# A two-layer recurrent kernel: root, rounding and biases of the last stage redistributed over the engines, two weight chunks loaded earlier

## The edit

- The inverse root of variance plus epsilon was nine small VectorE operations (a bit trick and two refinements). Now GpSimd takes the power -0.5 of the 128x4 tile.
- A rounding was two operations, adding a large constant in float32 and taking it away. Now the value plus 1536 is written as float16, and the constant is taken away in the copy that follows the transpose.
- Scaling the first product (ScalarE) and adding its bias b1 (GpSimd) become one VectorE operation out of PSUM.
- The second bias b2 was added by GpSimd to the residual. Now it is one more matmul of stage 1 (one for each quad), so that it lies in x1 already; a DMA copies x1 into the residual, and the copy that feeds the recurrence takes b2 off again.
- The first two weight chunks are loaded ahead of the large loads.
- Two short loads bring b2 and the recurrence's bias rows into the bias tile, whose preparation waits for them.

```diff
 # sync engine
+            load_weights(0)
+            load_weights(1)
             sp.dma_start(xt_sb[:, first:TOKENS], x_t[:, first:TOKENS]).then_inc(gru_x, 16)
             sp.dma_start(res[:, :, :], x_tok.rearrange("q (i n) -> q i n", i=QUADS)).then_inc(res_in, 16)
             sp.dma_start(we2_sb[:, :], we2).then_inc(exp_in, 16)
...
-            for c in range(QUADS):
-                if c >= 2:
-                    sp.wait_ge(w1_lo, c - 1)
-                sp.dma_start(w_stage[c % 2][:, 0:W_CHUNK], we1[:, c * W_CHUNK:(c + 1) * W_CHUNK])\
-                  .then_inc(w1_in[c % 2], 16)
+            sp.dma_start(b2_col[:, :], b2.rearrange("a n -> n a")).then_inc(l1_in, 16)
+            for c in range(2, QUADS):
+                sp.wait_ge(w1_lo, c - 1)
+                load_weights(c)
...
+            def keep(m):
+                sp.wait_ge(x1_ready, 2 * m + 2)
+                sp.dma_start(res[:, ds(2 * m, 2), :], x1[:, :, :]).then_inc(x1_kept, 16)
 # GpSimd, last stage
-            for m in range(-1, PAIRS + 2):
+            pool.wait_ge(consts, 12)
+            for m in range(-1, PAIRS + 3):
                 if 2 <= m < PAIRS - 3:
                     collect(m + 3, 0)
-                if m + 1 < PAIRS:
-                    pool.wait_ge(x1_ready, 2 * (m + 2))
-                    pool.tensor_tensor(res[:, 2 * (m + 1):2 * (m + 2), :], x1[:, :, :],
-                                       b2_sb[:, :].unsqueeze(1).to_broadcast([P, 2, D]), ALU.add).then_inc(x1_kept, 1)
+                if m >= 1:
+                    pool.wait_ge(var_ready, m)
+                    pool.tensor_tensor(rsq[:, :], var_e[:, :], minus_half[:, :], ALU.pow).then_inc(rsq_ready, 1)
                 if m < 2:
                     collect(m + 3, 0)
-                if 0 <= m - 2 < PAIRS:
-                    for p in range(2):
-                        pool.wait_ge(m1_scaled, 2 * (m - 2) + p + 1)
-                        pool.tensor_tensor(hid[:, p, :], hid[:, p, :], b1_sb[:, :], ALU.add).then_inc(hid_ready, 1)
                 if m + 3 < PAIRS:
                     collect(m + 3, 1)
-                if 0 <= m - 1 < PAIRS:
-                    pool.wait_ge(qm1_ready, 2 * m)
-                    if m >= 2:
-                        pool.wait_ge(q1T_done, m - 1)
-                    pool.tensor_scalar(q1[:, :, :], qm1[:, :, :], -MAGIC, 1.0, ALU.add, ALU.mult).then_inc(q1_ready, 1)
 # TensorE, stage 1, once for each quad
             def down_bias():
                 pe.matmul(y_ps[:, 0:D], ones_b[:, :], bias3[:, BS2_AT:BS2_AT + D], start=True, stop=False,
                           skip_group_check=True)
+                add(y_ps[:, 0:D], ones_b[:, :], bias3[:, BX_AT:BX_AT + D])
 # ScalarE, last stage
             def round1(m, p):
                 act.wait_ge(to_int_ready, m + 1)
                 if p == 0 and valid(m - 1, 0, PAIRS):
-                    act.wait_ge(q1_ready, m)
-                act.activation(qm1[:, p, :], ln1[:, p, :], ACT.Copy, bias=MAGIC,
-                               scale=to_int[:, p:p + 1]).then_inc(qm1_ready, 1)
+                    act.wait_ge(q1T_done, m)
+                act.activation(q1[:, p, :], ln1[:, p, :], ACT.Copy, bias=MAGIC_H,
+                               scale=to_int[:, p:p + 1]).then_inc(q1_ready, 1)
...
-            def integers2(m, p):
-                act.wait_ge(qm2_ready, 2 * m + 1 + p)
                 if p == 0 and valid(m - 1, 0, PAIRS):
                     act.wait_ge(q2T_done, 2 * m)
-                act.activation(q2[:, p, :], ln2[:, p, :], ACT.Copy, bias=-MAGIC).then_inc(q2_ready, 1)
-
-            def scale_m1(m, p):
-                act.wait_ge(m1_done, 2 * m + p + 1)
-                if p == 0:
-                    act.wait_ge(dq_ready, m + 1)
-                act.activation(hid[:, p, :], m1_ps[p][:, :], ACT.Copy, scale=dq[:, p:p + 1]).then_inc(m1_scaled, 1)
+                act.activation(q2[:, p, :], ln2[:, p, :], ACT.Copy, bias=MAGIC_H,
+                               scale=to_int[:, 2 + p:3 + p]).then_inc(q2_ready, 1)
 # VectorE, last stage
+                def hidden(p):
+                    if has_2:
+                        dve.wait_ge(m1_done, 2 * m - 3 + p)
+                        dve.scalar_tensor_tensor(hid[:, p, :], m1_ps[p][:, :], dq[:, p:p + 1], b1_sb[:, :], ALU.mult,
+                                                 ALU.add).then_inc(hid_ready, 1)
...
-                    n = sig(dve.tensor_scalar(var_e[:, :], mv[:, :, 1], EPS, None, ALU.add))
+                    dve.tensor_scalar(var_e[:, :], mv[:, :, 1], EPS, None, ALU.add).then_inc(var_ready, 1)
                     combined(0)
+                    if has_c:
+                        after(n)
+                    combined(1)
+                    if has_1:
+                        n = sig(centred1(0))
+                        centred1(1)
+                    if has_1 and valid(m - 2, 0, PAIRS):
+                        dve.wait_ge(q1_ready, 2 * m - 2)
+                    if has_3:
+                        n = sig(centred2(0))
+                        centred2(1)
+                    dve.wait_ge(rsq_ready, m)
                     after(n)
-                    n = sig(dve.tensor_scalar(half_bits[:, :], var_e[:, :].bitcast(I32), 1, None, ALU.logical_shift_right))
...
-                    n = sig(dve.scalar_tensor_tensor(rsq[:, :], rsq_t[:, 4, :], 0.5625, better[:, :], ALU.add, ALU.mult))
-                    after(n)
...
                     n = sig(dve.tensor_copy(dq_out[:, :], dq[:, 2:4]))
-                    if valid(m - 2, 0, PAIRS):
-                        dve.wait_ge(m1_scaled, 2 * m - 2)
+                    for p in range(2):
+                        hidden(p)
                     after(n)
-                    dve.tensor_tensor(dq[:, :], amax_e[:, :], step4[:, :], ALU.mult).then_inc(dq_ready, 1)
+                    if has_2:
+                        dve.wait_ge(hid_ready, 2 * m - 2)
+                    n = sig(dve.tensor_tensor(dq[:, :], amax_e[:, :], step4[:, :], ALU.mult))
+                    after(n)
```

More of the change, by code:

```diff
@@ L38 @@
 MAGIC = 12582912.0
+MAGIC_H = 1536.0
 N_SLOT_TILES = 2 * TOKENS // P + E - 1
@@ L52 @@
 BIAS_ROWS = N_BIAS // P
+BX_AT, RB_AT = N_BIAS, N_BIAS + P
+ROWS = BIAS_ROWS + 2
 W_SCALE = 64.0
@@ L79, in build @@
         ident = sb("ident", [P, P])
-        ident_b = sb("ident_b", [P, P], BF16)
+        ident_h = sb("ident_h", [P, P], F16)
         ones_b = sb("ones_b", [P, P], BF16)
@@ L104, in build @@
         wr_sb = sb("wr_sb", [P, E])
[L105 to L108, removed]
+        bias_in = sb("bias_in", [ROWS, P])
+        bias_r = sb("bias_r", [ROWS, 2, P])
+        bias_p = sb("bias_p", [ROWS, 3, P], BF16)
+        bias3 = sb("bias3", [P, ROWS * P], BF16)
         wx_sb = sb("wx_sb", [P, P])
@@ L123, in build @@
         ln2b_sb = sb("ln2b_sb", [P, HID])
-        b2_sb = sb("b2_sb", [P, D])
+        b2_col = sb("b2_col", [P, 1])
+        b2_off = sb("b2_off", [P, 1])
         xt_sb = sb("xt_sb", [P, TOKENS])
@@ L235, in build @@
         ln1 = sb("ln1", [P, 2, D])
-        qm1 = sb("qm1", [P, 2, D])
-        q1 = sb("q1", [P, 2, D], BF16)
+        q1 = sb("q1", [P, 2, D], F16)
         q1_t = sb("q1_t", [P, 2, P], BF16)
-        q2 = sb("q2", [P, 2, HID], BF16)
+        q2 = sb("q2", [P, 2, HID], F16)
         q2_t = sb("q2_t", [P, 2, HID], BF16)
@@ L319, in build @@
         x1_kept = sem("x1_kept")
+        b2_ready = sem("b2_ready")
         x1T_done = sem("x1T_done")
@@ L326, in build @@
         mv_init = sem("mv_init")
+        var_ready = sem("var_ready")
+        rsq_ready = sem("rsq_ready")
         n1_read = sem("n1_read")
         n2_read = sem("n2_read")
-        qm1_ready = sem("qm1_ready")
         q1_ready = sem("q1_ready")
@@ L395, in _ @@
             sp.dma_start(xt_sb[:, 0:first], x_t[:, 0:first]).then_inc(gru_in, 16)
[L396 removed]
+            sp.dma_start(bias_in[0:BIAS_ROWS, :], bias).then_inc(bias_loaded, 16)
             sp.dma_start(wp_sb[:, :], gru_wp).then_inc(gru_in, 16)
@@ L409, in _, with load_weights @@
                              bias_p[:, part, :]).then_inc(bias_moved, 16)
+            def load_weights(c):
+                sp.dma_start(w_stage[c % 2][:, 0:W_CHUNK], we1[:, c * W_CHUNK:(c + 1) * W_CHUNK])\
+                  .then_inc(w1_in[c % 2], 16)
+            load_weights(0)
+            load_weights(1)
             sp.dma_start(xt_sb[:, first:TOKENS], x_t[:, first:TOKENS]).then_inc(gru_x, 16)
@@ L414, in _ @@
                 sp.dma_start(dst[:, :], src).then_inc(l1_in, 16)
-            for dst, src in ((ln1w_sb, ln1_w), (ln1b_sb, ln1_b), (b1_sb, b1), (ln2w_sb, ln2_w),
-                             (ln2b_sb, ln2_b), (b2_sb, b2)):
+            for dst, src in ((ln1w_sb, ln1_w), (ln1b_sb, ln1_b), (b1_sb, b1), (ln2w_sb, ln2_w), (ln2b_sb, ln2_b)):
                 sp.dma_start(dst[:, :], src.to_broadcast([P, src.shape[1]])).then_inc(l1_in, 16)
-            for c in range(QUADS):
-                if c >= 2:
-                    sp.wait_ge(w1_lo, c - 1)
```

(108 more changed lines are left out.)

16 lines of the change are left out of this document (4 added, 12 removed).

## What the kernel has to compute

```python
def layernorm(x, w, b):
    mu = jnp.mean(x, axis=-1, keepdims=True)
    var = jnp.mean(jnp.square(x - mu), axis=-1, keepdims=True)
    return (x - mu) * jax.lax.rsqrt(var + EPS) * w + b
def act_quant_fake(x):
    scale = 127.0 / jnp.clip(jnp.max(jnp.abs(x), axis=-1, keepdims=True), EPS, None)
    return jnp.clip(jnp.round(x * scale), -128.0, 127.0) / scale
...
# one recurrent step, then the network
next_h = jnp.tanh(prev_h @ Wh + xw_t)        # xw_t = x @ Wx + b
h = layernorm(h, ln1_w, ln1_b)
h = bitlinear(h, w1, b1)                     # 128 -> 512, ternary weights
h = jax.nn.gelu(h, approximate=False)
h = layernorm(h, ln2_w, ln2_b)
out = bitlinear(h, w2, b2)                   # 512 -> 128; x + out is the result
```

## Where the time went without the edit

| what | value |
|---|---|
| time, median of 3 runs | 831.32 us (830.96 to 832.08) |
| the profiled execution's own time | 831.7 us |
| its span | 829.1 us |
| mean granted TensorE clock | 0.716 of full |
| busy, whole span: PE, DVE, ACT, POOL | 646.1, 586.0, 341.2, 274.9 us |
| busy, 580.0 to 829.1 us: PE, DVE, ACT, POOL | 143.4, 219.3, 142.4, 124.1 us |
| chain that ended last | PE 44%, DVE 33%, issue 10%, DMA 4% |

### Profiler output for the unedited kernel

The page is one execution under the profiler, slowest core; times in us unless marked ns, Lnnn a source line. Parts: engine busy times, 40 slices in busy tenths (PEclk is TensorE's granted clock), DMA queues, the critical chain, the costliest instruction groups (busy, mean ns, idle before and its releaser), DMA issues.

```text
span 829.1 us, 20173 instructions
## 1 busy us (share of the span) xinstructions
PE 646.1 (78%) x5071; PEld 510.9 (62%) x5072; DVE 586.0 (71%) x2705; ACT 341.2 (41%) x1123; POOL 274.9 (33%) x534
## 2 busy tenths in 40 slices
PE   2299999999999999949999999994775757575432
PEld 1277777777777777737777777773554646454311
DVE  4277777777887778875444444441489999999995
ACT  1133333333333333314444444442255666666563
POOL 4024444444444444450000000001776646563230
PEclk9996666666676656658999999998555555555655
DMA  7500000000000000021111111111110010100000
GB/s 254 213 22 28 27 27 27 27 27 27 27 27 27 27 27 27 24 64 43 51 51 51 51 51 51 51 51 36 38 33 22 26 32 25 35 25 13 8 12 26
DMA packets 40506, 35.40 MB, mean 43 GB/s; under 512 B 6979, under 2 KB 37024, under 8 KB 40096
## 3 DMA queue, kind: packets, MB, share of 16 engines
q1 hardware_dynamic: 35520, 26.32, 10.3%
q0 software_dynamic: 4096, 8.40, 3.4%
q10 hardware_dynamic: 864, 0.39, 0.2%
HBM read 22.96 MB, written 12.06 MB: 42 GB/s over the span
## 4 chain that ended last, share of the span: by engine, by line
PE 44%; DVE 33%; issue 10%; DMA 4%; ACT 3%; POOL 3%; SPq 2%; DVEq 1%; ACTq 0%; POOLq 0%
PE bank L616 10%; PE bank L828 9%; PE bank L838 6%; PE bank L813 3%; PE bank L831 3%; PE bank L626 3%; PE bank L604 2%; DVE g_rh L1189 2%; DVE amax L1536 2%; DVE g_rh_p L1191 2%; DVE xt_sb L1528 2%; POOL we_sb L555 2%; DVE stats L1476 2%; PE bank L633 2%; ACT g_r L967 2%
## 5 line engine op out<-in xcount | busy, mean ns | idle before, releaser
L555 POOL DMA_INDIRECT we_sb<-slots_out,slot x64 | 65.4, 1022 | 226.2 <-DMA slots_out<-e_y 204.5
L828 PE MATMUL bank<-we_sb,xg_t 128*128 x450 | 99.6, 332 | 0.0
L626 PE MATMUL bank<-ws_sb,h 128*128 128x128 f32 x256 | 90.8, 456 | 0.0
L909 PE MATMUL bank<-r_t,rwh_sb 128*128 128x32 f32 x254 | 74.2, 385 | 15.0 <-ACT r_t L1101 13.8
L909 PEld LDWEIGHTS bank<-r_t,rwh_sb 128*128 128x128 f32 x254 | 64.1, 311 | 28.6 <-ACT r_t L1101 26.6
L1029 ACT ACTIVATE e_at<-bank 128x384 f32<-128x384 f32 x75 | 36.8, 490 | 103.9 <-PE bank L813 103.9
L616 PE MATMUL bank<-g_rh_p,w_prod 128*128 128x32 f16 x384 | 50.8, 198 | 35.6 <-DVE g_rh L1189 19.6
L616 PEld LDWEIGHTS bank<-g_rh_p,w_prod 128*128 128x128 f16 x384 | 35.3, 112 | 66.8 <-ACT g_z L969 22.2
L537 POOL DMA_INDIRECT slots_in<-h_tok,sent x64 | 65.8, 1028 | 25.9 <-issue 25.4
L971 ACT ACTIVATE g_c<-bank 128x32 f32<-128x32 f32 x128 | 25.2, 197 | 106.0 <-PE bank L616 106.0
L1364 DVE TENSOR_TENSOR xg_t<-bank,xg_t 128x128 f16<-128x128 f32 x75 | 21.8, 291 | 63.6 <-ACT xg_t L1021 63.6
(11 more groups left out here) (220 smaller groups left out, 1850.5 us busy)
## 6 DMA issues: line engine op xcount, KB each, us to landing
xg<-slots_in SPq DMA_DIRECT2D x75, 64.0 KB, 1.7
slots_out<-e_y SPq DMA_DIRECT2D x75, 64.0 KB, 1.6
e_gl<-in_we SPq DMA_DIRECT2D x32, 144.0 KB, 2.1
we_sb<-in_we SPq DMA_DIRECT2D x1, 2304.0 KB, 16.6
res<-in_x_tok SPq DMA_DIRECT2D x1, 2048.0 KB, 11.5
out<-o_sb SPq DMA_DIRECT2D x32, 64.0 KB, 1.5
xt_sb<-in_x_t SPq DMA_DIRECT2D x1, 1792.0 KB, 7.1
slots_in<-h_tok,sent POOLq DMA_INDIRECT x64, 2.3
```

Of the source, the lines that this page charges most:

```text
L555: pool.indirect_dma_start(out=y_got[:, k, 2 * m + p, :], out_offset=None, in_=slots_out, in_offset=bass.IndirectOffsetOnAxis(ap=slot[:, k, ...
L626: return pe.matmul(a_ps[:, at], h2[p][:, :, :], ws1_sb[:, at], start=(part == 0), stop=False, skip_group_check=True)
L828: pe.matmul(ps[p][:, 0:HR], xg_t[p][:, x_part, :], we1_p[:, ds(e * (2 * HR) + (at + w_part * W_LO), HR)], start=(x_part == 0 and w_part == ...
L909: pe.matmul(rx_ps[p][:, s * BATCH:(s + 1) * BATCH], rwh_sb[:, :], prev, start=False, stop=False, skip_group_check=True).then_inc(r_done, 1)
```

## On the chip

Change in run time: -5.2%.

| | before | after |
|---|---|---|
| time, median | 831.7 us (830.96 to 832.14, 4 runs) | 788.97 us (786.38 to 791.37, 4 runs) |
| span of the profiled execution | 829.1 us | 784.6 us |
| first copy of a weight chunk on ScalarE begins at | 33.35 us | 18.78 us |
| first operation of the last stage on VectorE begins at | 580.39 us | 565.33 us |
| last stage from there to the end of the span | 248.7 us | 219.3 us |

The ratio is 0.948, 95% interval 0.9465 to 0.9495. Of the 44.5 us that the span lost, 15.1 us were gone before the last stage began and 29.4 us went in it.

The account below looks back on a forecast made before the run. A ScalarE wait was taken to bound the start and VectorE the last stage, with the ScalarE and TensorE loop perhaps setting it afterwards. 831.3 - 14 (start) - 28 (passes) + 2 (matmuls) = 791 us, range 778 to 804 us.

Parts of the forecast that it names:

- The start, -14 us: At the start, ScalarE's 14.59 us wait for its first weight chunk goes almost whole with two chunks loaded early: -14 us.
- VectorE sets the pass, held by GpSimd: In the last stage VectorE sets the 14.0 us pass; some 3 us of it is stretching, which goes.
- All the holding put down to b1's two additions: In a last-stage pass, the some 3 us of stretching is about what two 1.43 us GpSimd additions take.
- The root, -1.3 us: In each last-stage pass, the root's nine small operations leave VectorE: about 1.3 us unstretched.
- The loop through ScalarE and TensorE sets about 12 us: In the last stage this loop may set about 12 us, so 2.0 us over some 14 passes: -28 us.
- One more matmul in each quad, +2 us: One more 128x128 matmul in each of 32 quads: 9.5 us at most, mostly falling into waits, so +2 us.
- The power on GpSimd makes it slower: If its round trip lasts 6 us, 2.4 us covered, 16 passes lose 58 us: about 849 us; chance of slower 0.03.

## Review

### Why the prediction held, and which of its steps did not

791 us was predicted, 788.97 us measured. The main causes of the 42.7 us are two. Loading two weight chunks ahead of the large loads ended a wait at the start: alone it took the kernel before from 831.95 to 817.6 us. In the last stage VectorE sets the pace, and it was held while GpSimd made wide additions, that is, its operations lasted longer than elsewhere because they waited for GpSimd's. These additions and the root left, for less new work: a pass, one turn of that stage's loop, fell from 13.54 to 11.56 us (mean of passes 6 to 14). With the root, the scaling of the first product and the addition of its bias b1 put back together the kernel after took 811.63 us, so these three moves are worth 22.7 us and the rest of the change in the last stage, the second bias b2 and the roundings, about 6.0 us.

- **The start, -14 us: right.** ScalarE waited 14.59 us for a chunk queued behind over 6 MB. With only the two loads moved in the kernel before the wait was gone, the chunk's copy began at 18.68 us instead of 33.35 us, and the kernel took 14.4 us less.
- **VectorE sets the pass, held by GpSimd: right, a little too large.** The prediction took 3.0 us of a 14.0 us pass for holding. The balance of the mean passes gives 2.35 us: the pass fell by 1.98 us (13.54 to 11.56), of which the root was 1.03 us, while 1.40 us of work came in (1.98 - 1.03 + 1.40). That GpSimd's additions do this was shown with two that nobody waits for: the kernel after took 823.92 us with them, 35.0 us more, and in the pass looked at a pair of 512-wide VectorE operations went from 1.41 to 4.00 us beside 2.50 us of additions. The Trainium skill's "SBUF — State Buffer" (Who interferes with whom, and its Summary: rules for kernel authors) says that a VectorE instruction with two inputs in SBUF contends with a GpSimd instruction that reads SBUF, and that the second to issue blocks until the first is done. This trace agrees on the blocking, with 2.59 us lost for 2.50 us; which of the two came first it does not settle, as the held operation is recorded from 691.54 us and the additions from 691.81 us.
- **All the holding put down to b1's two additions: too much, as b2 was left out.** The prediction matched 3 us with twice 1.43 us. With b1 alone put back on GpSimd (and the scaling on ScalarE) the kernel took 793.8 us, only 4.8 us more, as VectorE was held 1.8 us in the pass looked at and had 1.40 us less to do. With the root on VectorE, as in the kernel before, b1 put back cost 10.0 us (801.6 to 811.63 us) and 1.98 us of holding in the mean pass: additions and root meet, as two small operations of the root were then held about 1.07 us each. That leaves 0.37 of the 2.35 us for b2 and the rounding on GpSimd. One addition of b2's size in each pass, which nobody waits for, cost 4.7 us. The pass that the prediction read shows both.

VectorE in order of time, kernel before:

```profile
724.21 1.08 DVE L1442 SCALAR_TENSOR_TENSOR n<-bank,mv,ln1w_sb 128x128 f32<-128x128 f32 x1
...
725.40 0.34 DVE L1442 SCALAR_TENSOR_TENSOR n<-bank,mv,ln1w_sb 128x128 f32<-128x128 f32 x1
725.67 1.04 DVE L1502 TENSOR_TENSOR rsq_t<-rsq_t,var_e 128x4 f32<-128x4 f32 x1
```

GpSimd in order of time, kernel before:

```profile
724.52 0.74 POOL L570 TENSOR_TENSOR res<-x,b_sb 128x256 f32<-128x256 f32 x1
725.42 2.50 POOL L577 TENSOR_TENSOR xt_sb<-xt_sb,b_sb 128x512 f32<-128x512 f32 x2 [0.16 <-ACT xt_sb L1084]
```

Beside b2's addition an operation of line 1442 takes 0.74 us more than its twin. Beside b1's two additions line 1502 takes 0.88 us more than the 156 ns it needs alone, and line 1449 1.09 us more than its twin (1.83 and 0.74 us): 2.0 us for b1 and 0.7 us for b2, 2.7 us and not 3.0 us in this pass. Line 1442 reads one input from PSUM and ends together with line 1495 before it (1.15 us from 724.14 us), so which of these two was held is open.

- **The root, -1.3 us: right in kind.** Put back alone it took the kernel after to 801.6 us and lengthened the pass by 1.03 us. Its large busy time of before, 702 ns for one 128x4 operation, was holding: alone it takes 156 ns.
- **The loop through ScalarE and TensorE sets about 12 us: wrong.** The prediction had 11.2 us for VectorE and then counted 2.0 instead of 2.8 us a pass for that loop. The pass came to 11.56 us, but VectorE is nearly never idle in it: in passes 6 to 14 it is busy for 99.73 of 104.05 us. The loop was waiting instead: from 600 to 740 us ScalarE's Gelu waited 22.9 us in 12 waits for VectorE's new operation, the scaling with b1. The missing 0.36 us lie in VectorE's own terms: the mean pass of before was 13.54 and not 14.0 us, the holding 2.35 and not 3.0 us, the root 1.03 and not 1.3 us, the new work 1.40 and not 1.5 us. So the allowance of 0.8 us for a loop that did not set the pace made up for terms counted too large: that 2.0 us were predicted and 1.98 us measured is in part luck.
- **One more matmul in each quad, +2 us: no cost seen.** From ScalarE's first to its last copy of the state in the recurrence (37.9 to 346.6 us before, 23.9 to 331.9 us after) it is 308.7 and 308.0 us.
- **The power on GpSimd makes it slower: small.** The prediction put it at 58 us if the round trip lasts 6 us. The power takes 1.14 us and in full passes is ready in time, but for 0.5 us of waiting in all. In the first two passes it stands behind gathers in GpSimd's order, and VectorE waits for it.

VectorE in order of time, kernel after, the first two passes:

```profile
584.79 0.61 DVE L1519 SCALAR_TENSOR_TENSOR ln<-n,rsq,ln1b_sb 128x128 f32<-128x128 f32 x2 [4.12 <-POOL rsq L586]
...
595.47 0.67 DVE L1519 SCALAR_TENSOR_TENSOR ln<-n,rsq,ln1b_sb 128x128 f32<-128x128 f32 x2 [6.16 <-POOL rsq L586]
```

These are 10.3 us of waiting, of which passes 1 and 2 show 2.1 us against before (19.5 to 21.6 us) and 4.5 us against the kernel after with the root back on VectorE (17.1 us); how much of the rest other waits would have taken was not separated.

### What to carry to other kernels

Before counting an operation that moves between VectorE and GpSimd, look for VectorE operations of one shape with two durations (here 1.83 and 0.74 us) and lay GpSimd's rows beside them: where GpSimd adds just beside the longer one, the gap was what its addition cost here, even where nobody waited for the result. An engine with much idle time is no free place for work if it holds another one; for a small operation like the power it was, outside the first two passes. And the first wait for a small transfer behind large ones could be read straight from the trace and came back nearly whole, 14.4 of 14.59 us.

### What the runs showed of the hardware that was not expected

- The waiting goes both ways. A 128x256 addition on GpSimd took 735 ns on average in the kernel before and 1.13 us where it met a 512-wide operation of VectorE, which lost 0.48 us to it. The cost thus depends on which operations meet: two 128x512 additions held VectorE 2.59 us where they ran back to back in 2.50 us, and 1.8 us where they took 3.04 us beside other operations of VectorE.
- The power on a 128x4 tile takes GpSimd 1.14 us and held nothing that the rows show. GpSimd in order of time, kernel after:

```profile
693.27 1.14 POOL L586 TENSOR_TENSOR rsq<-var_e,minus_half 128x4 f32<-128x4 f32 x1 [3.59 <-DVE var_e L1497]
694.60 1.22 POOL L571 DMA_INDIRECT we_sb<-slots_out,slot  x1 [0.19 <-issue]
```

Beside it line 1432 of VectorE, both inputs in SBUF, ran at 0.62 us for two, where the kernel before has 0.35 us for one. The Trainium skill's "SBUF — State Buffer" (Terms) says that the port pair which VectorE and GpSimd share is locked for the full instruction; for this short operation the rows show no such hold, as far as spans on GpSimd can be trusted. The gather behind it did not hold the pair of line 1452 (694.20 us) either, which took 1.40 us.
